# A graph network block: table rows by node, earlier reloads, and one-hots between convolution steps

**Profiler page.** One profiled execution on the slowest core, in us unless ns is written; L12 is line 12 of the kernel. 1 busy time (PEld: TensorE's weight loads), 2 busy tenths in 40 slices (PEclk: granted clock), 3 DMA queues, 4 the chain that ended last, 5 costly groups with the idle time before them and its releaser, 6 DMA issues.

```text
span 791.3 us, 19125 instructions
## 1 busy us (share of the span) xinstructions
PE 623.3 (79%) x5755; PEld 570.1 (72%) x5755; DVE 598.5 (76%) x1346; ACT 368.7 (47%) x1293; POOL 276.6 (35%) x278
## 2 busy tenths in 40 slices
PE   0063166565768999999999959998989899898995
PEld 0031155555658999998999849988989888898885
DVE  4899899999994566665666686987768877788762
ACT  4100011488884333223333347657646575465742
POOL 3353000000000000000000037877777777777771
PEclk9996555568576999999999989999999999999999
DMA  3500000000000000000122411111111111111111
GB/s 100 62 5 3 36 0 0 34 0 0 0 0 0 2 1 0 0 1 11 32 58 55 136 55 46 41 55 49 52 53 56 53 46 53 56 56 53 46 55 33
DMA packets 36310, 27.60 MB, mean 35 GB/s; under 512 B 14088, under 2 KB 32315, under 8 KB 36267
## 3 DMA queue, kind: packets, MB, share of 16 engines
q0 software_dynamic: 7936, 14.66, 6.7%
q1 hardware_dynamic: 23579, 12.08, 5.5%
q10 hardware_dynamic: 4752, 0.33, 0.5%
HBM read 19.30 MB, written 7.76 MB: 34 GB/s over the span
## 4 chain that ended last, share of the span: by engine, by line
PE 36%; POOL 27%; DVE 15%; issue 13%; ACT 4%; ACTq 2%; DMA 2%; DVEq 1%; PEldq 0%; POOLq 0%
POOL big L612 27%; PE ps L1496 9%; PE ps L1538 9%; DVE pairs L1026 4%; PE ps L1456 3%; ACT big L662 3%; PE ps L1481 3%; PE ps L1549 2%; DVE big L998 2%; PE ps L1519 1%; PE ps L1520 1%; PE ps L1617 1%; DVE big L936 1%; ACT big L649 1%; DVE big L937 1%
## 5 line engine op out<-in xcount | busy, mean ns | idle before, releaser
L662 ACT ACTIVATE big<-ps 125x125 f32<-125x125 f32 (+3 forms) x864 | 265.4, 374 | 86.7 <-PE ps L1581 25.1
L612 POOL DMA_INDIRECT big<-y_table,big x216 | 242.9, 1124 | 77.1 <-issue 76.8
L558 POOL IOTA big<- 128x256 f16 (+4 forms) x6 | 4.7, 794 | 382.7 <-PE ps L1538 382.3
L1595 PE MATMUL ps<-big,x_sb 125*128 125x125 f32 x650 | 125.9, 275 | 0.0
L662 ACT ACTIVATE slots<-ps 128x125 f32<-128x125 f32 (+6 forms) x125 | 26.1, 247 | 170.3 <-PE ps L1456 107.5
L1595 PEld LDWEIGHTS ps<-big,x_sb 125*128 125x128 f32 x650 | 98.1, 191 | 3.9
L1579 PE MATMUL ps<-big 128*128 128x250 f16 x338 | 94.0, 281 | 6.8 <-DVE big L1178 6.7
L1593 PE MATMUL ps<-big 125*128 125x250 f16 x338 | 92.1, 272 | 4.7 <-ACT big L662 4.7
L1026 DVE TENSOR_TENSOR pairs<-slots 128x3584 bf16<-128x3584 f16 (+1 forms) x50 | 91.5, 1886 | 4.3 <-PE ps L1481 3.9
L1594 PE MATMUL ps<-big 125*128 125x250 f16 x338 | 91.1, 269 | 0.0
L1481 PE MATMUL ps<-pairs 128*128 128x125 bf16 x625 | 63.2, 276 | 34.5 <-ACT big L662 25.1
(11 more groups left out here) (224 smaller groups left out, 1062.7 us busy)
## 6 DMA issues: line engine op xcount, KB each, us to landing
y_table<-features SPq DMA_DIRECT2D x25, 187.5 KB
big<-y_table,big POOLq DMA_INDIRECT x216
x_sb<-in_x SPq DMA_DIRECT2D x1, 1562.5 KB
out<-big SPq DMA_DIRECT2D x12, 125.0 KB
slots_dram<-slots SPq DMA_DIRECT2D x1, 650.0 KB, 3.0
big<-slots_dram SPq DMA_DIRECT2D x1, 650.0 KB, 7.5
scales_dram<-big SPq DMA_DIRECT2D x2, 225.0 KB, 2.8
big<-scales_dram SPq DMA_DIRECT2D x1, 450.0 KB, 4.9
```

Of the source, the lines that this page charges most:

```text
L612: pool.indirect_dma_start(out=feat_t[:, u, j * F:(j + 1) * F], out_offset=None, in_=y_table, in_offset=bass.IndirectOffsetOnAxis(ap=idx_t[ ...
L662: copy = lambda o, a: nc.scalar.activation(o, a, ACT.Copy)
L1595: mm(ps[:, FULL:FULL + P], x1_self[:, u, :] if last else x_sb[:, b, :], a1[:, at, :], start=first, stop=last).then_inc(block_used, 1)
```

**Old kernel.**

- median of three runs: 793.2 us (792.49 to 795.12)
- profiled execution, its own time: 793.02 us
- span of its trace: 791.3 us
- TensorE matmuls, busy: 623.3 us (79%)
- VectorE, busy: 598.5 us (76%)
- ScalarE, busy: 368.7 us (47%)
- GpSimd, busy: 276.6 us (35%), of which gathers 242.9 us in 216 instructions
- chain that ended last: PE 36%, POOL 27%, DVE 15%, issue 13%

**Reference program.**

```python
h = x @ W_self1 + mean_agg(x) @ W_neigh1 + b1
h = relu(h)
h = h @ W_self2 + mean_agg(h) @ W_neigh2 + b2
x = layernorm(x + h)
...
src_feats = x[src]
scale_r1 = (edge_weight + 1.0) * 0.5
for r in range(3):
    t = src_feats @ W[r].T
    if r == 1:
        t = t * scale_r1[:, None]
    msgs = msgs + t * (edge_type == r)[:, None]
out = segment_sum(msgs, dst) + x
out = (out - running_mean) * rsqrt(running_var + eps) * gamma + beta
x = layernorm(x + relu(out))
```

**Patch.** The table's rows are laid out by node (`node * 3 + type`) instead of by type (`type * 3125 + node`), so a store writes one run of 384 values per node instead of three of 128. SyncE issues the reloads after the stores of the first five tiles instead of after those of the first fifteen, the sorted records first. The buffers of the one-hots come to lie in the space of the first eleven adjacency tiles, GpSimd makes the place numbers when eleven tiles are done instead of 25 (`HOTS_FREED`), and VectorE's last three rounds of `second_conv` are unrolled, with the shifts of the types and the twelve instructions for dense tile 0's one-hots set one behind each step from step 10 to step 23.

```diff
-        y_table = nc.dram_tensor("y_table", (R * N, F), F32).ap()
+        y_table = nc.dram_tensor("y_table", (N * R, F), F32).ap()
...
         FREED = -(-(TILES * F + 3 * COLS + SLOT_WORDS + 4 * F) * 4 // (N * 2))
+        place_f = cut([ROWS, P])
+        place_again = cut([RANKS, PLACES, 2], F16)
+        records = slots_in.bitcast(F16).rearrange("p (t g) -> p t g", g=FIELDS * KEYS)
+        place_typ = [None, cut([RANKS, TILES, KEYS], F16), cut([RANKS, TILES, KEYS], F16)]
+        hots = [cut([RANKS, 5, PLACES * w], F16) for w in SPLIT]
+        HOTS_FREED = FREED + -(-(P + PLACES + TILES * KEYS + 5 * PLACES * KEYS // 2) * 4 // (N * 2))
+        assert HOTS_FREED <= 2 * SLOTS + 1
...
-        def pipeline(eng, step, peeled=1):
+        def pipeline(eng, step, peeled=1, tail=1, between=None):
...
                     step(back, has)
+                    if between and isinstance(i, int) and i > DTRIPS - 1 - tail:
+                        between(i, k)
...
-            with eng.Fori(peeled, DTRIPS - 1) as i:
+            with eng.Fori(peeled, DTRIPS - tail) as i:
                 trip(i)
-            trip(DTRIPS - 1, last=True)
+            for i in range(DTRIPS - tail, DTRIPS):
+                trip(i, last=(i == DTRIPS - 1))
...
-                            y_table.rearrange("(r n) f -> n r f", r=R)[bass.ds((i * SLOTS + k) * P, P), :, :],
-                            y_slot[:, k, :].rearrange("p (r f) -> p r f", r=R)).then_inc(y_stored[k], 16)
-
-                with sp.Fori(0, DTRIPS - 2) as i:
-                    store_rows(i)
+                            y_table.rearrange("(n r) f -> n (r f)", r=R)[bass.ds((i * SLOTS + k) * P, P), :],
+                            y_slot[:, k, :]).then_inc(y_stored[k], 16)
+
+                store_rows(0)
                 sp.wait_ge(sums2_ready, FREED)
                 sp.wait_ge(rows_saved, 48)
                 sp.wait_ge(slots_saved, 16)
+                sp.dma_start(slots_in, slots_dram).then_inc(L1_IN, 16)
                 sp.dma_start(rows_in, rows_dram).then_inc(L1_IN, 16)
                 sp.dma_start(scales_in, scales_dram).then_inc(L1_IN, 16)
-                sp.dma_start(slots_in, slots_dram).then_inc(L1_IN, 16)
...
-                for i in (DTRIPS - 2, DTRIPS - 1):
+                with sp.Fori(1, DTRIPS) as i:
                     store_rows(i)
...
-                pool.wait_ge(sums2_ready, nth(DTRIPS, SLOTS - 1))
+                pool.wait_ge(sums2_ready, HOTS_FREED)
                 iota(place_again, [[1, PLACES], [0, 2]], base=1).then_inc(place_made, 1)
...
-            V.scalar_tensor_tensor(out=rel_row, in0=typ_n, scalar=float(N), in1=src_n, op0=ALU.mult, op1=ALU.add)
+            V.scalar_tensor_tensor(out=rel_row, in0=src_n, scalar=float(R), in1=typ_n, op0=ALU.mult, op1=ALU.add)
...
-                pipeline(dve, second_conv)
-
-                dve.wait_ge(L1_IN, 16 * 3)
-                dst_typ = records[:, :, KEYS:2 * KEYS]
-                for r in (1, 2):
-                    step(V.tensor_scalar(place_typ[r], dst_typ, -float(r * TYPE_STEP), None, ALU.add))
...
+                def first_hots(i, k):
+
+                    if i == 2 and k == 0:
+                        dve.wait_ge(L1_IN, 16 * 3)
+                        dve.wait_ge(place_made, 2)
+                        shift_types(1)
+                    if i == 2 and k == 1:
+                        shift_types(2)
+                    if i == 2 and k >= 2:
+                        one_hot(0, 0, k - 2, fresh=True)
+                    if i == 3 and k < 3:
+                        one_hot(0, 0, k + 3)
+                    if i == 3 and k >= 3:
+                        one_hot(0, 1, k - 3, fresh=True)
+                    if i == 4 and k < 4:
+                        one_hot(0, 1, k + 2)
+
+                pipeline(dve, second_conv, tail=3, between=first_hots)
...
-                dve.wait_ge(place_made, 2)
-                one_hots_between(0, 0, True, nothing)
-                one_hots_between(0, 1, True, nothing)
```

More of the change, by code:

```diff
@@ L241, in gnn_block @@
         dst_t = cut([ROWS, 2, J * P])
-        place_f = cut([ROWS, P])
-        place_again = cut([RANKS, PLACES, 2], F16)
         z_t = cut([P, 2, F])
         result = cut([P, TILES, F])
-        records = slots_in.bitcast(F16).rearrange("p (t g) -> p t g", g=FIELDS * KEYS)
-        place_typ = [None, cut([RANKS, TILES, KEYS], F16), cut([RANKS, TILES, KEYS], F16)]
-        hots = [cut([RANKS, 5, PLACES * w], F16) for w in SPLIT]
         x1_self = cut([P, 2, F])
@@ L546, in _ @@
                         sp.dma_start(
-                            y_table.rearrange("(r n) f -> n r f", r=R)[bass.ds((i * SLOTS + k) * P, P), :, :],
-                            g_y_sb[:, one(i * SLOTS + k), :].rearrange(
-                                "p a (r f) -> p (a r) f", r=R)).then_inc(any_y_stored[k], 16)
+                            y_table.rearrange("(n r) f -> n (r f)", r=R)[bass.ds((i * SLOTS + k) * P, P), :],
+                            g_y_sb[:, one(i * SLOTS + k), :].rearrange("p a f -> p (a f)")).then_inc(any_y_stored[k], 16)
                 sp.wait_ge(any_normed, 2)
@@ L1143, in second_conv, with shift_types, one_hot @@
                                         ALU.mult).then_inc(x1_pairs, 1)
-                pipeline(dve, second_conv)
-                dve.wait_ge(L1_IN, 16 * 3)
-                dst_typ = records[:, :, KEYS:2 * KEYS]
-                for r in (1, 2):
-                    step(V.tensor_scalar(place_typ[r], dst_typ, -float(r * TYPE_STEP), None, ALU.add))
-                def hot_maker(d, h):
+                def shift_types(r):
+                    step(V.tensor_scalar(place_typ[r], records[:, :, KEYS:2 * KEYS], -float(r * TYPE_STEP), None, ALU.add))
+                def one_hot(d, h, n, fresh=False):
                     w, at = SPLIT[h], h * SPLIT[0]
@@ L1158, in hot_maker @@
                     typ = lambda r: by_place(place_typ[r][:, t, at:at + w], w // 2)
[L1159 to L1179, removed]
@@ new lines, in one_hot @@
+                    places = every_place(place_again, w // 2)
+                    if n == 0:
+                        if not fresh:
+                            dve.wait_ge(block_built, d * KEYS + (at + w - KEYS))
+                        V.tensor_tensor(hot(4), places, typ(1), ALU.is_equal).then_inc(hot1_step, 1)
+                    if n == 1:
+                        V.tensor_tensor(hot(0), places, col(0), ALU.is_equal)
+                    if n == 2:
+                        dve.wait_ge(hot1_step, d * 4 + (2 * h + 1))
+                        V.tensor_tensor(hot(3), hot(4), col(2), ALU.mult).then_inc(hot1_step, 1)
@@ new lines, in one_hot @@
+                    if n == 3:
+                        V.tensor_tensor(hot(1), places, col(1), ALU.is_equal)
+                    if n == 4:
+                        V.tensor_tensor(hot(2), places, typ(2), ALU.is_equal)
+                    if n == 5:
+                        dve.wait_ge(hot1_step, d * 4 + (2 * h + 2))
+                        V.tensor_tensor(hot(4), hot(4), col(3), ALU.mult).then_inc(hots_made[h], 1)
+                def first_hots(i, k):
[13 more added lines that the diff above has]
+                        one_hot(0, 1, k + 2)
@@ L1181, in destinations, with one_hots_between @@
+                pipeline(dve, second_conv, tail=3, between=first_hots)
+                def one_hots_between(d, h, fill):
+                    for n in range(6):
+                        one_hot(d, h, n)
+                        fill(n)
                 def destinations(q, u, part):
@@ L1265, in dense_step @@
                         dve.wait_ge(tile_done, d - 2)
-                    one_hots_between(d, 1, False, lambda part: destinations(d - 1, u, part))
+                    one_hots_between(d, 1, lambda part: destinations(d - 1, u, part))
                     norm_in(d - 1, 0)
@@ L1271, in dense_step @@
                     else:
-                        one_hots_between(d + 1, 0, False, lambda part: norm_in(d - 1, part + 1))
+                        one_hots_between(d + 1, 0, lambda part: norm_in(d - 1, part + 1))
                     norm_out(d - 1)
-                one_hots_between(1, 0, False, nothing)
+                one_hots_between(1, 0, nothing)
                 dense_step(1, 0)
@@ L1322, in _ @@
                 step(V.tensor_copy(g_typ_f[:], g_typ_i[:]))
-                V.scalar_tensor_tensor(out=g_rel_i[:], in0=g_typ_f[:], scalar=float(N), in1=g_src_f[:],
+                V.scalar_tensor_tensor(out=g_rel_i[:], in0=g_src_f[:], scalar=float(R), in1=g_typ_f[:],
                                        op0=ALU.mult, op1=ALU.add)
```

**Outcome.** The edit saved 0.81% of the run time.

| | before | after |
|---|---|---|
| median of six runs (range) | 792.85 us (792.15 to 795.12) | 786.54 us (786.22 to 787.53) |
| ratio after / before, 95% interval | | 0.9919, 0.9905 to 0.9934 |
| profiled execution, its own time | 793.02 us | 786.45 us |
| span of its trace | 791.3 us | 784.8 us |

The kernel became 0.8% faster, 6.3 us by the medians. The forecast was 789.7 us, 3.5 us faster, with a range of 785.5 to 794.5.

The account below looks back on a forecast made before the run. The prediction took GpSimd's 216 gathers to set the end: stores minus 2.5 us, first gather minus 3.2, moved one-hots plus 2.2, in sum -3.5 us; 793.2 - 3.5 = 789.7 us, between 785.5 and 794.5.

Parts of the forecast that it names:

- The stores: Stores of the table of transformed rows: one 1,536-byte piece per node instead of three of 512 bytes, minus 2.5 us.
- The first gather: GpSimd's first gather, 4.90 us beside VectorE's back-to-back one-hots, next 0.98: moving those away gives minus 3.2 us.
- The price: Second convolution on VectorE: twelve one-hots, one per step, exceed 0.66 us idle by 3.3 us, 1.1 hidden: plus 2.2 us.
- The head start: TensorE's dense work starts about 4 us earlier, but waits for gathers anyway, so not counted again.

**Why the prediction was right on the direction and short on the size.**

The main cause of the measured 6.3 us is that dense tile 0's twelve one-hots no longer stand on VectorE between the second convolution and the second layer. With the type shifts and the one-hots put back behind the convolution, and the new layout and the early reloads kept, the kernel took 794.06 us, and the whole gain was gone. Two ways in which they cost there were measured apart: they held up GpSimd's first gathers, worth 3.1 us, and TensorE's dense work could not start without them, worth 2.3 us. The first can be followed in the traces, the second cannot; by the medians some 0.9 us of the 6.3 belong to neither.

That the forecast came as near as 3.5 us is in part luck. Of its three terms only the first gather's 3.2 us held; the 2.5 us of gain for the stores and the 2.2 us of price for the moved one-hots were both wrong and nearly cancelled. What it left out, TensorE's head start, was worth 2.3 us by the run that held it back.

- The stores. The prediction said that one run of 1,536 bytes per node instead of three of 512 lets the last store land 2.5 us sooner. That step failed. In the two traces it landed after 6.04 and 5.31 us, but two other kernels with the old layout needed 5.25 and 4.63 us, and four more traces with the new layout 4.98 to 5.95 us. The changed kernel with the table laid out by type again took 787.73 us, which its interval does not separate from the change's 786.54. The estimate compared a store into device memory behind other stores with one load that took 2.6 us; a single landing time was read as a price of the short runs. The Trainium skill's "DMA: Bandwidth & Descriptors", Specifications, puts the least transfer for line rate at 512 bytes, and these landings agree with it: runs three times as long changed nothing that can be seen.

- The first gather. The prediction said that it was slow because it lay beside VectorE's back-to-back one-hots, and counted 3.2 us. This was right, in mechanism and size. It took 4.90 us before and 1.04 after; with just those six one-hots left out of the kernel before, it took 1.04 us and the kernel 789.97 us, 3.1 us less. With six spare one-hots put beside the gathers in the changed kernel, the time rose from 786.84 to 789.35 us, but its first six gathers took only 0.5 to 0.8 us longer than in the two traces of the change, so that run does not show by which way it lost. The Trainium skill's "SBUF — State Buffer", Who interferes with whom, says that a VectorE instruction with two SBUF inputs contends with a GpSimd instruction that reads SBUF, and these runs agree, 4.90 against 1.04 us. The same section takes descriptor generation to be spared by two-tensor operations such as these, as an inference; this indirect gather was held up all the same, and no run here shows which part of it waited.

- The price. The prediction let the one-hots between the convolution's steps cost 2.2 us, because 1.00 us does not fit into 0.66 us of idle time. That step failed: the second convolution took 84.1 us after and 84.4 before. (It took 85.8 and 85.9 us in two other traces, with the granted clock at 0.83 in the 10 us around its start and not at 1.00, long before the first one-hot.) The idle time was read from the end of the last instruction of a step, but the next instruction starts 0.14 us after that one's start (417.18 and 417.32), before its 0.23 us are over, and a step also had slack inside it, in waits that vanish when VectorE runs a little late: its starts lay 2.60 us apart from the first to the last instruction before (395.07 to 397.67) and lie 2.38 us apart after (414.80 to 417.18). With 0.14 and 1.01 us that makes 3.53 us, against a period of 3.49. The second half's steps need 3.39 us and win the few hundredths back. The sum should have gone by starts, not by idle time.

- The head start. The prediction saw TensorE start about 4 us earlier and left it out, since TensorE waits 15.5 us for gathered rows anyway. That step failed. It started 6.6 us earlier (460.0 instead of 466.6), and with the dense work alone held back by about 5 us the kernel took 788.87 us, 2.3 us more than the change. Where these 2.3 us went the traces do not show. The chain of waits of both kernels runs through the gathers, and these never waited for TensorE; they took 305.5 us with the dense work held back, but 303.6 and 304.9 us in two traces of one and the same changed kernel. That a later TensorE moves VectorE's one-hots against the gathers and so makes other gathers slow would fit, but it was not tested.

The two traces differ by 6.5 us, near the medians, but not all of it is the change. The gathers start 1.1 us earlier, of which 1.0 us lies in the start of the second convolution, which in eight traces varied by 2.7 us without following any edit. The gathers up to the eleventh gathered tile's last take 3.8 us less, about what the first gather saved (4.90 against 1.04 us). The rest, 1.65 us, is TensorE's clock: TensorE's stage of the last gathered tile but one ran at a granted clock of 0.70 to 0.75 before and 1.00 after. Such a stage of 5.88 instead of 4.23 us came up three times before and three times after, each time behind a wait of 2 to 3 us for rows. Inside the stream the next stage then finds its rows ready and makes up for it; on the last tile but one nothing makes up for it. In the eight traces this stage took 5.88 us in both kernels whose first gather was slow, and 4.1 to 4.2 us in the other six. That fits a change that moves it for good, but one execution of each does not show it.

Also open is why a gather beside one-hots takes 4.8 to 4.9 us in one place and 1.4 to 1.9 in another. In all eight traces one gather of 5.27 or 5.28 us remains later in the first or second gathered tile. The ten gathers of 4.78 us or more have their end in common: each ended 0.89 to 0.99 us, about the length of a free gather, after VectorE had started its first instruction with a single input tensor behind the two-input ones (a reciprocal or a statistics instruction). Other gathers, of 1.4 to 1.9 us, ended while two-input one-hots still followed each other, so this is not the whole rule.

**What to carry to other kernels.**

An indirect gather issued by GpSimd is not free of VectorE. Where the gathers set the end, look at the durations of the single gathers rather than at their mean, and move back-to-back two-input VectorE work away from their start. Count the room for an instruction in a pipelined step by the period minus the distance of starts: here 3.49 - 2.38 = 1.11 us, where the profile showed 0.66 us idle. And an engine that waits later on can still be worth starting early (2.3 us here): measure the head start before leaving it out. Last, compare several executions stage by stage before a difference of one or two microseconds is given to an edit: a stage at a lower clock was worth 1.65 us here, and the start of an untouched stage varied by 2.7 us.

**What the runs showed that was not expected.**

In twelve of the convolution's 3.49 us steps VectorE took an extra one-hot of 0.95 to 1.09 us, and the convolution's 84 us did not change. A gather that takes 0.94 to 1.04 us alone took 5.27 or 5.28 us once in every trace, beside VectorE's alternating long and short instructions. The start of the second convolution varied by 2.7 us between executions (367.8 to 370.5 us), in line with no edit, which is as much as the smaller effects studied here.
